# One expert for each half of a mixture-of-experts tile

**Profile.** One profiled execution on the slowest core, in us unless ns is written; L12 is line 12 of the kernel. 1 busy time (PEld: TensorE's weight loads), 2 busy tenths in 40 slices (PEclk: granted clock), 3 DMA queues, 4 the chain that ended last, 5 costly groups with the idle time before them and its releaser, 6 DMA issues.

```text
span 562.6 us, 14908 instructions
## 1 busy us (share of the span) xinstructions
PE 542.8 (96%) x5602; PEld 486.6 (86%) x5602; DVE 257.8 (46%) x526; ACT 269.3 (48%) x497; POOL 220.8 (39%) x165
## 2 busy tenths in 40 slices
PE   8999998999999999999999999999999999999991
PEld 6888877889899999999989999999999998888991
DVE  5659822443344444444444444444444445433440
ACT  5956265445344444444444444444444444333540
POOL 1000040333163527063535464435443545555552
PEclk9999699999999999999999999999999999999997
DMA  9992848777776757766676676657666445434422
GB/s 310 432 291 48 264 175 270 183 214 209 206 171 155 174 144 179 217 160 161 156 166 161 163 188 149 173 141 180 157 165 144 103 87 94 67 59 58 59 49 33
DMA packets 60230, 91.63 MB, mean 163 GB/s; under 512 B 8560, under 2 KB 38896, under 8 KB 59824
## 3 DMA queue, kind: packets, MB, share of 16 engines
q1 hardware_dynamic: 42432, 63.56, 35.8%
q0 software_dynamic: 17728, 27.04, 27.2%
HBM read 71.81 MB, written 23.50 MB: 169 GB/s over the span
## 4 chain that ended last, share of the span: by engine, by line
PE 82%; DMA 11%; issue 2%; DVE 1%; ACT 1%; POOL 1%; SPq 1%; DVEq 0%; POOLq 0%; ACTq 0%
PE bank L714 27%; PE bank L741 9%; PE bank L743 9%; PE bank L742 9%; PE bank L672 8%; PE bank L575 5%; PE bank L696 5%; DMA out<-attn_rows 3%; DMA out<-y,list 3%; DMA x_normed<-x 2%; PE bank L620 2%; PE bank L562 2%; DMA toeplitz<-z_reversed 2%; PE bank L608 1%; PE bank L687 1%
## 5 line engine op out<-in xcount | busy, mean ns | idle before, releaser
L523 ACT ACTIVATE gelu<-bank 128x512 f32<-128x512 f32 x136 | 81.2, 597 | 222.8 <-PE bank L714 221.1
L714 PE MATMUL bank<-xT_split,w1s 128*128 128x256 bf16 x1632 | 183.7, 273 | 1.3 <-issue 1.3
L384 POOL DMA_INDIRECT out<-y,list x68 | 113.0, 1661 | 180.7 <-DMA out<-attn_rows 94.7
L714 PEld LDWEIGHTS bank<-xT_split,w1s 128*128 x1632 | 159.6, 98 | 19.8 <-issue 1.4
L743 PE MATMUL bank<-w2s,gelu_lo 128*128 x544 | 148.3, 273 | 0.0
L742 PE MATMUL bank<-w2s,gelu_hi 128*128 x544 | 148.3, 273 | 0.0
L741 PE MATMUL bank<-w2s,gelu_hi 128*128 x544 | 148.3, 273 | 0.0
L963 DVE TENSOR_TENSOR gelu_lo<-gelu,gelu_hi 128x512 bf16<-128x512 f32 x136 | 93.8, 692 | 114.8 <-ACT gelu_hi L524 114.8
L363 POOL DMA_INDIRECT x_sorted<-xn_table,list x72 | 83.4, 1159 | 81.5 <-DVE list L931 46.6
L980 DVE TENSOR_SCALAR y<-bank,gate 128x256 f32<-128x256 f32 x68 | 32.6, 483 | 107.1 <-PE bank L743 82.4
L524 ACT ACTIVATE gelu_hi<-bank 128x512 bf16<-128x512 f32 x136 | 80.6, 593 | 0.0
(11 more groups left out here) (114 smaller groups left out, 418.4 us busy)
## 6 DMA issues: line engine op xcount, KB each, us to landing
toeplitz<-z_reversed SPq DMA_DIRECT2D x32, 1024.0 KB, 7.0
w_stage<-w1T SPq DMA_DIRECT2D x16, 512.0 KB, 6.2
w_stage<-w2T SPq DMA_DIRECT2D x16, 512.0 KB, 5.8
x_normed<-x SPq DMA_DIRECT2D x8, 512.0 KB, 7.2
xn_table<-x_normed SPq DMA_DIRECT2D x8, 512.0 KB, 12.6
out<-attn_rows POOLq DMA_DIRECT2D x16, 256.0 KB
x_sorted<-xn_table,list POOLq DMA_INDIRECT x72, 3.6
out<-y,list POOLq DMA_INDIRECT x68
```

Source lines behind the costliest of these rows:

```text
L384: nc.gpsimd.indirect_dma_start(out=out[:, :], out_offset=bass.IndirectOffsetOnAxis(ap=idt[:, 2 * n + m:2 * n + m + 1], axis=0), in_=y[:, m ...
L523: nc.scalar.activation(act[:, q % 2, :], ps_h[q][:, :], ACT.Gelu)
L714: ins = nc.tensor.matmul(o, w1s[:, e, wl, k, c * P:(c + 1) * P], xT[:, xl, k, :], start=(k == 0 and wl + xl == 0), stop=(k == KD - 1 and w ...
```

**Timings so far.**

| | before |
|---|---|
| median of 3 runs | 566.99 us (565.21 to 581.75) |
| the profiled execution | 564.36 us |
| its span in the trace | 562.6 us |
| TensorE busy | 542.8 us, 96% |
| VectorE / ScalarE / GpSimd busy | 257.8 / 269.3 / 220.8 us |
| mean granted TensorE clock | 0.985 |
| W1 passes (L714) | 1632, 48 a tile |
| scatters (L384) | 68, two a tile |

**Reference program.**

```python
xn = _layernorm(x, axis=-1)
x = x + _L0_attn_ref(xn, W_A, W_V, W_O, b_O) + _L0_ffn_ref(xn, router_w, w1, w2)

# _L0_attn_ref: z = softmax over the sequence of x @ W_A
out = jnp.einsum('bhij,bjhd->bihd', roll, v).reshape(B, S, E)   # roll: lower-triangular Toeplitz of z
return jnp.einsum('bse,fe->bsf', out, W_O) + b_O

# _L0_ffn_ref: 8 experts, H = 1024, D = 256
topk_vals, topk_idx = jax.lax.top_k(probs, 2)
for eid in range(8):
    w = sum of vals where idx == eid
    h = gelu(x_flat @ w1[eid].T, approximate=False)
    out = out + w[:, None] * (h @ w2[eid].T)
```

**Patch.** Each expert's part of the list is padded to a multiple of 128, so a tile's two halves may belong to two experts. Each half reads its expert number and its W1 and W2 by it; W1 runs as 96 passes of 128 columns a tile. The number of tiles that are run is half of the number of half tiles, rounded up, and is at most 36. As a token can now be in both halves of a tile, the second scatter waits for the first.

```diff
-NTILE = (2 * TOK) // TS + NE - 1
-NCOL = NTILE * TS // P
+NCOL = ((2 * TOK) // P + NE - 1 + 1) // 2 * 2
+NTILE = NCOL // 2
...
-                    if m == 0 and n > 0:
-                        pool.wait_ge(acc_out, 16 * ahead)
+                    if n + m > 0:
+
+                        pool.wait_ge(acc_out, 16 * (ahead + m))
...
-                e = pe.value_load(tei[0:1, n:n + 1], min_val=0, max_val=NE - 1)
+                e = [pe.value_load(tei[0:1, u:u + 1], min_val=0, max_val=NE - 1) for u in (2 * n, 2 * n + 1)]
...
-                    for c in (2 * q, 2 * q + 1):
-                        o = ps_h[q][:, (c % 2) * TS:(c % 2 + 1) * TS]
+                    for c, m in ((2 * q, 0), (2 * q, 1), (2 * q + 1, 0), (2 * q + 1, 1)):
+                        o = ps_h[q][:, (c % 2) * TS + m * P:(c % 2) * TS + (m + 1) * P]
...
-                                ins = nc.tensor.matmul(o, w1s[:, e, wl, k, c * P:(c + 1) * P], xT[:, xl, k, :],
+                                ins = nc.tensor.matmul(o, w1s[:, e[m], wl, k, c * P:(c + 1) * P],
+                                                       xT[:, xl, k, m * P:(m + 1) * P],
...
-            step(nc.vector.tensor_scalar(e8i[:, 0, :], ps_cnt[:, 0:NE], float(TS - 1), None, ALU.add))
-            step(nc.vector.tensor_scalar(e8i[:, 1, :], e8i[:, 0, :], 8, None, ALU.arith_shift_right))
+            step(nc.vector.tensor_scalar(e8i[:, 0, :], ps_cnt[:, 0:NE], float(P - 1), None, ALU.add))
+            step(nc.vector.tensor_scalar(e8i[:, 1, :], e8i[:, 0, :], 7, None, ALU.arith_shift_right))
...
+            step(nc.vector.tensor_scalar(tef[:, NCOL:NCOL + 1], tef[:, NCOL:NCOL + 1], 1.0, None, ALU.add))
+            step(nc.vector.tensor_copy(tei[:, :], tef[:, :]))
+            nc.vector.tensor_scalar(tei[:, NCOL:NCOL + 1], tei[:, NCOL:NCOL + 1], 1, None,
+                                    ALU.arith_shift_right).then_inc(tiles_done, 1)
```

More of the change, by code:

```diff
@@ L46 @@
 EPS = 1e-5
-C_ID, C_S, C_PAD, C_KEY, C_E = 0, P, P + NTILE, P + NTILE + NCOL, P + NTILE + NCOL + NE
+C_ID, C_S, C_PAD, C_KEY, C_E = 0, P, P + NCOL, P + 2 * NCOL, P + 2 * NCOL + NE
 C_F = C_E + NE
@@ L100, in build @@
         ohv = sb("onehot_v", [P, 2, NCOL, KB], F16, zone)
-        ge = sb("tile_ge", [P, 2, NTILE, NE], F32, zone)
+        ge = sb("half_ge", [P, 2, NCOL, NE], F32, zone)
         idf = sb("list_f", [P, 2, NCOL], F32, zone)
@@ L168, in build @@
         e64 = sb("expert_pairs", [P, 3, NE, NE], F32)
-        teoh = sb("tile_onehot", [P, NTILE, NE], F32)
-        tef = sb("tile_place_f", [P, NTILE + 1], F32)
-        tei = sb("tile_place", [P, NTILE + 1], I32)
+        teoh = sb("half_onehot", [P, NCOL, NE], BF16)
+        tef = sb("half_place_f", [P, NCOL + 1], F32)
+        tei = sb("half_place", [P, NCOL + 1], I32)
         idt = sb("list", [P, NCOL], U32)
@@ L271, in for_tiles @@
             eng.wait_ge(tiles_done, 1)
-            used = eng.value_load(tei[0:1, NTILE:NTILE + 1], min_val=2 * TOK // TS, max_val=NTILE)
+            used = eng.value_load(tei[0:1, NCOL:NCOL + 1], min_val=2 * TOK // TS, max_val=NTILE)
             for n in range(MAYBE, NTILE):
@@ L740, in tile @@
                         hi, lo = gh[:, c, m * P:(m + 1) * P], gl[:, c, m * P:(m + 1) * P]
-                        nc.tensor.matmul(ps_y[m], hi, w2s[:, e, c, D:2 * D], start=(c == 0), stop=False)
-                        nc.tensor.matmul(ps_y[m], hi, w2s[:, e, c, 0:D], start=False, stop=False)
-                        ins = nc.tensor.matmul(ps_y[m], lo, w2s[:, e, c, 0:D], start=False, stop=(c == KH - 1))
+                        nc.tensor.matmul(ps_y[m], hi, w2s[:, e[m], c, D:2 * D], start=(c == 0), stop=False)
+                        nc.tensor.matmul(ps_y[m], hi, w2s[:, e[m], c, 0:D], start=False, stop=False)
+                        ins = nc.tensor.matmul(ps_y[m], lo, w2s[:, e[m], c, 0:D], start=False, stop=(c == KH - 1))
                     ins.then_inc(g2_done, 1)
@@ L861, in _ @@
             step(nc.vector.tensor_reduce(e[2], held_by, AX.X, ALU.add))
-            step(nc.vector.scalar_tensor_tensor(e[3], e[2], float(TS), ps_cnt[:, NE:2 * NE], ALU.mult, ALU.add))
+            step(nc.vector.scalar_tensor_tensor(e[3], e[2], float(P), ps_cnt[:, NE:2 * NE], ALU.mult, ALU.add))
             step(nc.vector.tensor_tensor(rank[:, :, :], prefix[:, :, :],
@@ L915, in _ @@
                                                    ALU.mult, ALU.subtract).then_inc(zsplit_done, 1)
-            tiles = cf[:, C_S:C_S + NTILE].unsqueeze(2).to_broadcast([P, NTILE, NE])
+            halves = cf[:, C_S:C_S + NCOL].unsqueeze(2).to_broadcast([P, NCOL, NE])
             step(nc.vector.tensor_tensor(e[6], e[2], e[0], ALU.add))
-            step(nc.vector.tensor_tensor(ge[:, 0], tiles, e[6].unsqueeze(1).to_broadcast([P, NTILE, NE]), ALU.is_ge))
-            step(nc.vector.tensor_tensor(ge[:, 1], tiles, e[2].unsqueeze(1).to_broadcast([P, NTILE, NE]), ALU.is_ge))
+            step(nc.vector.tensor_tensor(ge[:, 0], halves, e[6].unsqueeze(1).to_broadcast([P, NCOL, NE]), ALU.is_ge))
+            step(nc.vector.tensor_tensor(ge[:, 1], halves, e[2].unsqueeze(1).to_broadcast([P, NCOL, NE]), ALU.is_ge))
             step(nc.vector.tensor_tensor(teoh[:, :, :], ge[:, 1], ge[:, 0], ALU.subtract))
[L922 to L925, removed]
+            step(nc.vector.tensor_reduce(tef[:, 0:NCOL], ge[:, 0], AX.X, ALU.add))
+            step(nc.vector.tensor_scalar(tef[:, 0:NCOL], tef[:, 0:NCOL], float(NE - 1), None, ALU.min))
+            step(nc.vector.tensor_reduce(tef[:, NCOL:NCOL + 1], e[0], AX.X, ALU.add))
+            step(nc.vector.tensor_scalar(tef[:, NCOL:NCOL + 1], tef[:, NCOL:NCOL + 1], 1.0, None, ALU.add))
+            step(nc.vector.tensor_copy(tei[:, :], tef[:, :]))
+            nc.vector.tensor_scalar(tei[:, NCOL:NCOL + 1], tei[:, NCOL:NCOL + 1], 1, None,
+                                    ALU.arith_shift_right).then_inc(tiles_done, 1)
             v.wait_ge(listmm_done, NBLK)
@@ L948, in gates @@
                 nc.vector.tensor_tensor(g8[:, :, :], xs[:, n % 2, :, D:ROW],
-                                        teoh[:, n:n + 1, :].to_broadcast([P, 2, NE]),
+                                        teoh[:, 2 * n:2 * n + 2, :],
                                         ALU.mult).then_inc(g8_done, 1)
@@ L1005 @@
     cf[:, C_ID:C_ID + P] = np.eye(P)
-    cf[:, C_S:C_S + NTILE] = np.arange(NTILE)
+    cf[:, C_S:C_S + NCOL] = np.arange(NCOL)
     cf[:, C_PAD:C_PAD + NCOL] = TOK // 2 + (np.arange(NCOL) % 2)[None, :] * P + np.arange(P)[:, None]
```

**Effect.** New time over old: 1.1886, so slower.

The changed kernel takes 673.31 us (670.86 to 674.01, 4 runs); the kernel before, on the same chip, 573.23 us in the median of its four runs (565.21 to 581.75). Set against the two of these at 565.21 and 566.99 us, the ratio is 1.1886, with a 95% interval of 1.1825 to 1.1947: slower by about 19%, far outside the forecast range of 580 to 640 us. Executions of both kernels come in two kinds, one some 15 us longer and at a mean clock near 0.95 instead of 0.98, and where such a one was traced TensorE ran at half clock for 38 to 41 us before the first tile; all four of this measurement of the changed kernel are of the longer kind. In a later measurement one execution took 656.47 us, at a clock of 0.982, against some 564 us for the kernel before in the same rounds: like for like the change costs about 92 us, or 16%.

What follows compares the result with a forecast made beforehand. TensorE was taken to bound the tiles, with GpSimd's additions just fitting behind. Scatter +14 us in late tiles and +18 us in the middle, setup and tail +3, W1 +4: 567 + 39 = 606 us, range 580 to 640.

Steps and rivals of the forecast that it cites:

- the price of W1: W1 blocks on TensorE: 96 passes of 128 columns for 48 cost at most 0.3 us more a tile, +4 us in all.
- The scatter in line: Second scatter waits for the first's landing: about +3.4 us in each of four late tiles (+14 us), +18 us in the middle.
- The tile count: Number of tiles run: stays near 34; one chance in four of one tile fewer, worth 10.9 us.
- The end: Setup and tail of the kernel, taken together: +3 us.

**Why the prediction was wrong.**

The direction was right and the size was not: 606 us were forecast, with 640 us as the upper end, and 673.3 us were measured. That the direction held is in part luck, as most of the forecast's 39 us were for a cost that the changed kernel hardly pays.

**The main cause is the addressing of W1.** In the changed kernel each half of a tile has its expert in a register of its own, and the weight addresses of its W1 passes are computed by register operations on TensorE's queue: 64 a tile, two for three passes. One round of operation and the load behind it takes 124 ns, so three passes take 248 ns, and a W1 block about 8.2 us instead of 5.24 us; with that a tile takes 3.0 us more, 96.5 us in 32 tiles. In the kernel before, with 32 such operations a tile, three passes of 256 columns took 3 x 109 = 327 ns and hid them. With W1's two registers and 96 passes put alone into the kernel before, it took 672.9 us against 565.35 us; with the same 96 passes ordered so that both halves share each computed address (32 operations), 574.6 us. So neither the narrow passes nor their weight loads cost much; the register operations of the second half did.

**The step that failed** is the price of W1. The prediction put at most 0.3 us a tile, and 4 us in its sum, from a line through a pass of 256 columns (109 ns) and the convolution's passes of 72 columns (36 ns). The convolution's addresses are constants of the program, and the W1 passes before were long enough to hide theirs: neither row showed a short pass with an address from a register. Measured: 3.0 us a tile. For passes whose addresses are constants or shared, the bound held: 5.36 us a block, 0.12 us over 5.24 us.

**The scatter in line**, by which a tile's second scatter waits for the first one's landing, was forecast at +3.4 us in each of four late tiles, which carry an addition of attention rows each, and +18 us in the middle, 32 us in all. Put alone into the kernel before, it costs about that in the tiles: the kernel took 605.6 us at the least, about 41 us more, of which 31 us lie in the tiles, 19 us in the first 28 and 12 us in the last four. But the forecast added this to W1, and in the changed kernel it is nearly all hidden: the longer W1 block lengthens each tile by 3.0 us, and the additions fit in again. With the second halves scattered to a tensor of their own, and so without the wait, the changed kernel gained 4.9 us, and the traces show no tile shorter on the mean. With W1's addresses made constant, on the other hand, the additions into the output led, with DMA at 61% of the chain that ended last, and the kernel stayed at 587.6 us or more. The two costs are rivals for one tile's time, so the larger counts, not the sum. Why that wait has to be there, the Trainium skill says in "DMA: Bandwidth & Descriptors", section "Rules for kernel authors": an accumulating DMA reads its destination and writes it later, and another write that lands in between is lost. No run here shows such a loss.

**The tile count** was put at 34, with one chance in four for 33. It was 33, worth one late tile of 10.9 us. **The end** was put with setup at 3 us: the last tile and the end took 5.0 us more.

**The half clock before the tiles**, 41 us long in the changed kernel's trace, was in no term. All four executions of the first measurement had the low mean clock that goes with it; in a later one without it the kernel took 656.5 us. Without it too the range was missed, by the W1 term.

**What to carry to other kernels.**

A pass whose operand's address comes from a register has a second price beside its columns: the register operations on the engine's own queue. Count them per pass (they stand in the trace's view of one line, not among the busy times) and compare their rounds with the pass that has to hide them before passes are halved; order the passes so that one computed address serves several. When two chains compete for the same tile, test each alone and both together, since a cost that is real alone (41 us here for the scatter in line) may be hidden behind the other (4.9 us beside W1).

**What the runs showed of the hardware.**

A register operation is recorded with 46 ns, but in the changed kernel's W1 block the load behind it starts 95 ns after the operation's start; with nothing to hide it, a round took 124 ns. Its plainest sign on the page was 57.8 us of idle time before W1's weight loads, put down to "issue" for 10.0 us, while the passes counted as busy: TensorE's 96% hid passes that waited for their addresses.

The end of TensorE's program costs time with work long done. The five tiles that are not run are jumped over one by one; the last jumps in the traces of the kernel before and of that kernel with W1's two registers alone (start us, ns, what):

```
552.76 3200 COMPARE_BRANCH   before
556.02 3115 COMPARE_BRANCH   before
559.19 3030 COMPARE_BRANCH   before, end of span 562.6
655.05 2977 COMPARE_BRANCH   two registers
658.09 4698 COMPARE_BRANCH   two registers
662.84 3037 COMPARE_BRANCH   two registers
665.94 4644 COMPARE_BRANCH   two registers, end of span 670.9
```

A jump takes 3.0 to 4.7 us in these rows. In these two traces it was TensorE's last jump, not the last scatter, after which the span closed: 16.4 us after the last scatter's start with two registers (654.50 to 670.9), 10.7 us before (551.89 to 562.6). The difference, 5.7 us, is a part of the 108 us that the two registers cost. In the changed kernel, with three tiles to jump over, the last jump ended at 667.8 us, ahead of the span's end at 671.8 us.

The clock before the tiles, in the changed kernel and in the kernel before (stretch, its length, busy times of PE, PEld, DVE, ACT and POOL, the granted clock, the DMA share and GB/s):

```profile
10.00:50.00 40.00, 38.30 (x190) 37.38 (x190) 14.23 (x65) 23.22 (x50) 1.51 (x3) 0.56 0.86 296
```

```profile
10.00:40.00 30.00, 29.28 (x227) 25.90 (x225) 18.19 (x73) 23.37 (x52) 1.50 (x3) 1.00 1.07 378
```

In the changed kernel's trace the clock fell from 2.4 to 1.2 GHz at 14.8 us, after the warm-up passes had ended at 9.8 us and short waits for normalised rows (0.26, 1.16 and 0.26 us) had followed, and it rose again at 55.7 us though TensorE was busy all the while. The trace of the kernel before with W1's two registers had waits of 0.20, 1.16 and 0.27 us at the same place, its warm-up had ended at 10.8 us, and its clock stayed at 2.4 GHz there. What tips it was not tried.
